# Moving the second batch's GELUs ahead of the attention's exponentials, and reordering the set-up by group

### What does this kernel compute?

```python
x = x + tanh(g_xattn[0]) * L0_xattn(layernorm(x), ctx)   # attention on 77 context rows, relu
x = x + tanh(g_ffn[0])   * L0_ffn(layernorm(x))          # quantised feed-forward, hidden 1024
x = x + tanh(g_xattn[1]) * L1_xattn(layernorm(x), ctx)   # causal attention, then context attention, MLP
x = x + tanh(g_ffn[1])   * L1_ffn(layernorm(x))          # 8 experts, top 2

def L0_ffn(x):
    h = layernorm(x) * ln1_g + ln1_b
    h = bitlinear(h, w1, b1)         # rows rounded to 8-bit codes, weights to -1, 0, 1
    h = gelu(h)                      # exact
    h = layernorm(h) * ln2_g + ln2_b # over 1024
    return bitlinear(h, w2, b2)
```

### What was edited?

The second batch's eight GELUs all come before the first exponential of the attention of batch 0, four beside the transposes and queries and four beside the values. Their outputs and the per-row scalars get a place for each row. Means and reciprocal roots are computed for four rows at once. The rest of each row is put between the score tiles. In stage A, batch 0's groups go ahead of batch 1's and of the weight scale's work on each engine. The core of the diff:

```diff
-        y2 = y2_v.rearrange("p (u h) -> p u h", u=2)
+        y2_more = [y2_v, y2_more_v, h_v[:, 0:2 * H], h_v[:, 2 * H:4 * H]]
+        def y2_row(t):
+            held = y2_v if t < TB else y2_more[(t - TB) // 2]
+            return held[:, (t % 2) * H:(t % 2 + 1) * H]
@@ GpSimd
-            for g in range(GB):
-                a_add_b2(g)
+            pool.wait_ge(b1_high, 2)
+            pool.tensor_tensor(b1_parts[:, 2, :], b1_rest[:], b1_parts[:, 1, :], ALU.subtract).then_inc(b1_left, 1)
             for g in range(GB):
                 a_codes(g)
             for g in range(GB, NG):
                 a_rsqrt(g, 1.0 + LN_EPS, LN_EPS ** 2, 1)
-            for g in range(GB, NG):
+            for g in range(NG):
                 a_add_b2(g)
...
+            hidden_rstd(TB, G)
+            row_codes(TB)
+            row_codes(TB + 1)
+            hidden_rstd(TB + G, G)
+            for t in range(TB + 2, NT):
                 row_codes(t)
@@ ScalarE, set-up
             for g in range(GB):
                 a_copy_hT(g)
+            for g in range(GB):
+                a_exponential(g)
+            for g in range(GB):
+                a_copy(g, "pT", lambda c: probsT[:, g, :], 1, a_pT)
...            (sums of |w1| and |w2|)
+            for g in range(GB):
+                a_relu_of(g)
+            su_copy(4)
             for g in range(GB, NG):
                 a_copy_hT(g)
@@ ScalarE, woven part
+            gelu(TB)
+            gelu(TB + 1)
             c_copy_nT(0, 0)
+            gelu(TB + 2)
             c_copy_nT(0, 1)
+            gelu(TB + 3)
+            for k in range(DC * GB):
+                square(TB + k)
+                c_copy_qm(0, k)
...
+            for i in range(G):
+                gelu(TB + G + i)
+                c_copy_vp(0, G + i)
+                if i == 2:
+                    scale_row(TB)
...
+            for i in range(1, TB):
+                c_exponential(0, i)
+                c_copy_pT(0, i)
+                if i < TB - 1:
+                    copy_q2T(TB + i)
+                if i in (2, 3):
+                    scale_row(TB + 2 + i)
+                elif i in (5, 6):
+                    scale_row(TB + 1 + i)
@@ VectorE
             c_moments_of(0, 0)
+            a_round(2)
+            a_inverses(TB, G)
             finish(TB - 2)
             finish(TB - 1)
             dve.drain()
             c_moments_of(0, 1)
             c_normalise(0, 0)
             c_normalise(0, 1)
-            a_round(2)
+            start_rows(TB, G)
             a_round(3)
-            a_inverses(1)
+            a_inverses(TB + G, G)
...
+            centre(TB)
+            hidden_row(TB)
+            hidden_row(TB + 1)
+            start_rows(TB + G, G)
+            hidden_row(TB + 2)
+            c_tile(0, 0)
+            hidden_row(TB + 3)
+            for i in range(1, TB):
+                c_tile(0, i)
+                finish(TB + i - 1)
+                if i in (2, 3):
+                    hidden_row(TB + 2 + i)
+                elif i in (5, 6):
+                    hidden_row(TB + 1 + i)
@@ TensorE, set-up
+            for g in range(GB):
+                a_probsT(g)
+            for g in range(GB):
+                a_attention(g)
+            su_step(4)
             for g in range(GB, NG):
                 a_transposes(g)
@@ TensorE, woven part
+            pe.wait_ge(f_fin, TB)
+            codes_transposed(GB, bank16(7)).then_inc(a_qT_psum, 1)
+            pe.wait_ge(a_qT, GB + 1)
+            inverse_transposed(bank16(7), 2, TB, G)
+            first_layer(TB)
+            first_layer(TB + 1)
+            c_transposes(0, 0)
+            first_layer(TB + 2)
+            c_transposes(0, 1)
+            first_layer(TB + 3)
+            c_queries(0, 0)
+            c_queries(0, 1)
+            for i in range(G):
+                c_values(0, i)
+            codes_transposed(GB + 1, bank16(7)).then_inc(a_qT_psum, 1)
...
+            for i in range(G):
+                first_layer(TB + G + i)
+                c_values(0, G + i)
+            pe.wait_ge(c_vp, TB)
+            c_score(0, 0)
+            transposes(TB)
+            for i in range(TB):
+                c_tile(0, i)
+                if i < TB - 1:
+                    second_layer(TB + i)
+            transposes(NT - 1)
+            second_layer(NT - 1)
```

More of the change, by code:

```diff
@@ L180, in gated_blocks_kernel @@
         top, total, sx1 = (v.rearrange("p (g j) -> p g j", g=NG) for v in small_v[3:6])
-        wscale, wscale_inv, wscale_127, ysum, ysq, neg_mean, rstd2, vmax, sx2, outscale, w_abs, w_sum = (
-            v[:, 0:2] for v in small_v[6:18])
+        wscale, wscale_inv, wscale_127, w_abs, w_sum = (v[:, 0:2] for v in small_v[6:11])
+        ysum, ysq, neg_mean, rstd2, vmax, sx2, outscale = small_v[11:18]
         graw, minus_magic = small_v[18][:, 0:4], small_v[18][:, 8:9]
@@ L414, in fill, with __init__, use @@
                 return self.bank(*which), self.full[n % self.size]
-        a_ring = Ring("a_ring", 0, 6, (("hT", 2), ("scores", 1), ("pT", 1), ("att", 2), ("qT", 1)), NG)
+        class OrderedRing(Ring):
+            def __init__(self, name, first, size, order):
+                self.first, self.size, self.order = first, size, order
+                self.full = [sem(f"{name}_full{k}") for k in range(size)]
+                self.read = [sem(f"{name}_read{k}") for k in range(size)]
+            def use(self, turn, g, what, half=0):
+                return self.order.index((what, g, half))
+        A_SIZES = {"hT": 2, "scores": 1, "pT": 1, "att": 2, "qT": 1}
+        A_ORDER = [(what, g, half) for what, g in (
+            ("hT", 0), ("hT", 1), ("scores", 0), ("scores", 1), ("pT", 0), ("pT", 1), ("att", 0), ("att", 1),
+            ("hT", 2), ("hT", 3), ("scores", 2), ("scores", 3), ("pT", 2), ("pT", 3), ("att", 2), ("att", 3),
+            ("qT", 0), ("qT", 1)) for half in range(A_SIZES[what])]
+        a_ring = OrderedRing("a_ring", 0, 6, A_ORDER)
         D_STEPS = (("pT", 1), ("att", 2), ("nT", 2), ("pre", 2), ("ff", 2), ("n4T", 2), ("logits", 1))
@@ L639, in a_codes, with hidden_rstd @@
                 pool.tensor_scalar(q1[:, g, :, :], h1[:, g, :, :], -MAGIC, 1.0, ALU.add, ALU.mult).then_inc(a_q, 1)
[L641 to L644, removed]
+            def hidden_rstd(t, rows=1):
+                pool.wait_ge(f_sq, t + rows)
+                rsqrt(rstd2[:, t:t + rows], ysq[:, t:t + rows], 1.0 / H, LN_EPS, minus_half[:, 0:rows], f_rstd)
             def row_codes(t):
@@ L648, in row_codes @@
                 pool.wait_ge(f_scaled, t + 1)
+                if t >= TB + 2:
+                    pool.wait_ge(f_qT_psum, t - 1)
                 pool.tensor_scalar(q2[:, u, :], v2[:, u, :], -MAGIC, 1.0, ALU.add, ALU.mult).then_inc(f_q, 1)
@@ L672, in _ @@
                     hidden_rstd(t + 2)
[L675 to L682, removed]
+            c_rsqrt(0, 0)
+            a_codes(GB)
+            c_rsqrt(0, 1)
+            a_codes(GB + 1)
+            hidden_rstd(TB, G)
[3 more added lines that the diff above has]
+            for t in range(TB + 2, NT):
                 row_codes(t)
@@ L872, in copy_inverse, with copy_inverse_of, b1_part @@
                                ).then_inc(a_inverseT, 1)
+            def copy_inverse_of(g):
+                act.wait_ge(a_inverseT_psum, g - GB + 2)
+                act.activation(inverseT[:, g * G * P:(g + 1) * G * P], bank16(7)[0:9, 0:G * P], ACT.Copy
+                               ).then_inc(a_inverseT, 1)
+            def b1_part(k, src):
+                act.activation(b1_parts[:, k, :], src, ACT.Copy).then_inc(b1_high, 1)
+            su_copy(0)
+            su_copy(1)
             act.wait_ge(in_gates, 32)
             act.activation(gates[:], graw, ACT.Tanh).then_inc(gates_made, 1)
-            su_copy(0)
-            su_copy(1)
+            act.wait_ge(in_b1, 16)
+            b1_part(0, b1_s[:])
             su_copy(3)
@@ L888, in _ @@
             act.drain().then_inc(su_abs, 1)
+            for g in range(GB):
+                a_relu_of(g)
+            su_copy(4)
             for g in range(GB, NG):
                 a_copy_hT(g)
-            su_copy(4)
-            for g in range(NG):
-                a_exponential(g)
             act.wait_ge(b1_left, 1)
[L895 to L901, removed]
+            b1_part(1, b1_rest[:])
             for n, (w_s, t_s) in enumerate(((w1_s, t1_s), (w2_s, t2_s))):
@@ L905, in _ @@
                                bias=minus_magic).then_inc(su_tern, 1)
+            for g in range(GB, NG):
+                a_exponential(g)
+            for g in range(GB, NG):
+                a_copy(g, "pT", lambda c: probsT[:, g, :], 1, a_pT)
             for n in range(15, 19):
@@ L917, in gelu @@
             def gelu(t):
-                u = t % 2
                 act.wait_ge(f_hidden, t + 1)
-                act.activation(y2[:, u, :], hidden_banks(t).rearrange("p a n -> p (a n)"),
+                act.activation(y2_row(t), hidden_banks(t).rearrange("p a n -> p (a n)"),
```

(205 more changed lines are left out.)

62 lines of the change are left out of this document (12 added, 50 removed).

### What did one profiled run look like?

The page is one execution under the profiler, slowest core; times in us unless marked ns, Lnnn a source line. Parts: engine busy times, 40 slices in busy tenths (PEclk is TensorE's granted clock), DMA queues, the critical chain, the costliest instruction groups (busy, mean ns, idle before and its releaser), DMA issues.

```text
span 786.1 us, 13707 instructions
## 1 busy us (share of the span) xinstructions
PE 575.8 (73%) x4080; PEld 409.5 (52%) x4136; DVE 513.1 (65%) x1196; ACT 312.1 (40%) x640; POOL 310.0 (39%) x275
## 2 busy tenths in 40 slices
PE   4686664687789475697682735657999999999991
PEld 2665232453455253465461424436777878787760
DVE  3559599733655699748989776882555556565650
ACT  2455686256687431221341312202433443433430
POOL 2243443200111156784634434231445445445431
PEclk9857676696999578699775865557999999999996
DMA  8500000000000003231232013221222322222314
GB/s 275 171 27 29 0 1 0 1 0 1 0 1 0 1 19 116 80 125 36 81 134 80 28 54 107 57 98 52 44 42 42 53 42 43 46 47 43 52 24 125
DMA packets 33045, 42.81 MB, mean 54 GB/s; under 512 B 5382, under 2 KB 29162, under 8 KB 32971
## 3 DMA queue, kind: packets, MB, share of 16 engines
q1 hardware_dynamic: 25515, 31.90, 12.3%
q0 software_dynamic: 7488, 10.39, 8.3%
HBM read 32.88 MB, written 11.47 MB: 56 GB/s over the span
## 4 chain that ended last, share of the span: by engine, by line
PE 45%; DVE 25%; issue 9%; DVEq 7%; ACT 6%; POOL 3%; DMA 2%; SPq 1%; POOLq 1%; ACTq 1%
PE ps L2202 14%; PE ps L2210 7%; PE ps L1749 7%; PE ps L2212 5%; PE ps L1997 4%; DVE acc L1392 3%; DVE stats L1152 3%; DVE EWS L1305 2%; DVE acc L1383 2%; DVE EWS L1309 1%; DVE acc L1160 1%; DMA res<-in_x_dram 1%; DVE EWS L1295 1%; ACT L980 1%; PE ps L2186 1%
## 5 line engine op out<-in xcount | busy, mean ns | idle before, releaser
L2202 PE MATMUL ps<-xT,EWS 128*128 128x128 bf16 x1872 | 159.2, 223 | 5.6 <-DVE xT L1660 4.3
L2202 PEld LDWEIGHTS ps<-xT,EWS 128*128 x1872 | 132.1, 99 | 43.3 <-issue 8.3
L1131 ACT ACTIVATE hid<-ps,expert_b 128x128 f32<-128x128 f32 x312 | 84.7, 382 | 109.6 <-PE ps L2202 109.5
L778 POOL DMA_INDIRECT sum_rows<-rows_out,dst_now x39 | 69.3, 1777 | 113.9 <-DVE src_now L1670 84.2
L2210 PE MATMUL ps<-EWS,hid 128*128 x263 | 100.0, 383 | 1.9 <-DVE hid L1679 1.6
L2212 PE MATMUL ps<-EWS,hid 128*128 x312 | 85.5, 274 | 3.8 <-issue 1.2
L1660 DVE COPY xT<-ps 128x512 bf16<-128x512 bf16 x39 | 16.5, 423 | 78.8 <-PE ps L2186 78.8
L769 POOL DMA_INDIRECT rows_in<-split_rows,src_now x39 | 41.6, 1067 | 34.3 <-DVE src_now L1670 23.6
L589 POOL TENSOR_SCALAR rstd<-moments 128x4 f32<-128x4 f32 x28 | 6.7, 238 | 113.2 <-DVEq L1156 113.0
L1392 DVE SCALAR_TENSOR_TENSOR acc<-acc,rstd,beta_s 128x256 f32<-128x256 f32 x48 | 49.3, 1085 | 1.1 <-issue 0.3
L1679 DVE TENSOR_TENSOR hid<-hid 128x1024 bf16<-128x1024 f32 x39 | 47.9, 1229 | 2.9
(11 more groups left out here) (276 smaller groups left out, 1237.1 us busy)
## 6 DMA issues: line engine op xcount, KB each, us to landing
stage_in<-in_L_ffn_W_dram SPq DMA_DIRECT2D x32, 512.0 KB, 3.3
res<-in_x_dram SPq DMA_DIRECT2D x4, 512.0 KB, 9.2
split_rows<-EWS SPq DMA_DIRECT2D x4, 512.0 KB, 4.6
sum_rows<-res SPq DMA_DIRECT2D x4, 512.0 KB, 3.8
EWS<-in_L_ffn_w_dram SPq DMA_DIRECT2D x1, 1024.0 KB, 10.5
stage_in<-in_L_ffn_w_dram SPq DMA_DIRECT2D x1, 1024.0 KB, 12.6
rows_in<-split_rows,src_now POOLq DMA_INDIRECT x39, 2.8
sum_rows<-rows_out,dst_now POOLq DMA_INDIRECT x39, 3.8
```

The costliest lines, as they stand in the source:

```text
L778: pool.indirect_dma_start(out=sum_rows, out_offset=bass.IndirectOffsetOnAxis(ap=dst_now[:, u:u + 1], axis=0), in_=rows_out[:, u, :], in_of ...
L1131: last = act.activation(hid[:, v, m * P:(m + 1) * P], bank(2 + 2 * v + m // 4)[:, (m % 4) * P:(m % 4 + 1) * P], ACT.Gelu_apprx_tanh, bias= ...
L2202: last = pe.matmul(dst, lhsT, rhs, start=(n == 0), stop=(n == len(terms) - 1))
```

### What were the times without the change?

| what | value |
|---|---|
| median of 3 runs | 788.71 us (787.38 to 789.22) |
| profiled execution | 787.81 us, its span 786.1 us |
| granted TensorE clock, mean | 0.816 |
| TensorE busy | 575.8 us (73%) |
| VectorE busy | 513.1 us (65%) |
| ScalarE busy | 312.1 us (40%) |
| GpSimd busy | 310.0 us (39%) |

### What happened to the run time?

Run time went down by 3.1%.

The changed kernel takes 764.19 us (median of 4 runs, 761.87 to 764.41) against 788.05 us (4 runs beside it): a ratio of 0.969, 95% interval 0.9666 to 0.9714.

The account below looks back on a forecast made before the run. The prediction took ScalarE to set the pace where the change acts, with its table swaps. 788.7 - 12 - 20 + 16 + 4 + 8 - 5 = 779.7, rounded to 779.5 us, range 768 to 792.

Parts of the forecast that it names:

- The swaps: Attention tiles: only one table swap is kept, about 19 us of ScalarE work goes, not all on the path; -12 us.
- The GELUs and first layers out of the tile loop and the last two rows off the tail: Woven part: eight GELUs and first layers leave the loop, two last rows no longer run alone after it; -20 us.
- The dearer head: Before the attention: eight first layers one at a time, 3.5 us each, +16 us; VectorE's rows 10 and 11, +8 us.
- Four more rows between later score tiles: Later attention tiles: four more rows delay the next maximum; -1 to +5 us, taken as 0.
- Rounding group 2 before the last finishes: End of the first batch's feed-forward: VectorE rounds group 2 before finishing the last two rows; +4 us.
- The set-up: Set-up: the first batch's groups run ahead, but the weight transposes still come last; -5 us with a wide error.
- The strongest way to slower: Head and four tiles: TensorE idles 10 us more than counted, set-up gives nothing; 794 us; chance of slower 0.21.

### Why the direction was right and the size was not

The kernel went from 788.1 to 764.2 us, -23.9 us, where 779.5 us (768 to 792) had been forecast. Measured alone, the new set-up order gives -11.6 us and the new woven part -10.7 us. So the set-up is about half of the gain; the first batch's groups go ahead of the second's on every engine, and the first row of the feed-forward starts 11.3 us earlier. The main cause inside the woven part is that ScalarE no longer swaps its function table twice a tile: with the second batch's GELUs turned into a function that needs no swap, and every instruction left in its old place, the kernel gained 13.8 us; with fourteen table loads put back into the new order, by seven one-column GELUs of 0.20 us, it lost 16.3 us. The remaining moves of the woven part nearly cancel: a longer head against shorter tiles and almost no tail. Two terms of the forecast failed, both too small: the set-up (-5 us forecast, -11.6 measured) and the work moved out of the tile loop and the tail (-20 forecast, about -29 measured). Point by point:

- **The swaps, forecast -12 us, measured -13.8.** Right, and right in that not all of their 19.2 us was on the path: one load of the pair ran partly beside TensorE. The forecast counted half a microsecond of that load in each of seven tiles; the chain of the kernel before has it in four only. TensorE's wait for exponentials in the tiles fell from 14.6 to 4.8 us. Where they stand decides, not how busy ScalarE is. In the new order it is busy for 25.1 of 59.3 us, and fourteen loads still cost 16.3 us, because each pair falls between the arrival of the transposed codes and the exponential on which TensorE waits. The Trainium skill, "ScalarE: Activation LUTs", section "What ACT_TABLE_LOAD costs", gives 1283 ns for the load and 2.66 us for a switch with its drain. The trace agrees on the load (1283 ns mean of sixteen). No drain is seen beside it: the load begins 0.01 us after the scaling ahead of it, and the exponential 0.02 us after the load's end (188.16 and 1.28 against 189.46). A load cost 13.8 / 15 = 0.92 us of the kernel's time, and with the inserted GELUs 16.3 / 14 = 1.16 us, so the measurement decides.

- **The GELUs and first layers out of the tile loop and the last two rows off the tail, forecast -20 us together, measured about -29.** This is the step of the woven part that was mis-sized. The tiles became 27.6 us shorter; less the 13.4 us that the tiles lost by the missing swaps alone (84.8 to 71.4 us), 14.2 us are left. In them TensorE is busy 9.8 us less than in the loop without swaps (53.5 against 63.3; 12.9 us of first layers are gone, second layers of two more rows came in), and idle 4.4 us less (3.7 against 8.1). The tail went from 17.05 to 2.16 us, -14.9. Of the 22 us from 250 to 272 that the forecast took for the two rows alone, the first 5.6 belong to the last attention tile. The whole tail went, not a part of it: with the last two rows put back behind the attention the kernel lost 12.6 of the 23.9 us, and the tiles gained only 1.4 us. The rows are cheap inside the loop, since VectorE was busy for 33.4 of 59.3 us there.

- **The dearer head, forecast +16 us for first layers one at a time and +8 us for VectorE's rows 10 and 11, measured +25.3 together.** Right in size. From the last finish of batch 0 to the first exponential the head takes 50.96 us instead of 25.62: TensorE is busy for 15.4 us more (36.48 against 21.06), of which the first layers' matmuls are 15.0, and idle for 9.9 us more. A first layer with its GELU took 4.15 us the first time and about 2.9 us the other times, where 3.5 had been forecast. Most of the idle time is a single wait of 7.9 us for the first exponential. The forecast laid it to VectorE, and VectorE did work off row 10 before it took the first row maximum, ready at 186.65 us. But the wait ended with ScalarE, which the forecast had left out: its four squares, one row's scaling and the table load ran until 189.44 us, 2.8 us longer. That the size came out in spite of it is in part luck.

- **Four more rows between later score tiles, forecast -1 to +5 us and counted as nothing, measured as waits 1.4 us.** Right. VectorE's rows of tiles 12 and 13 stand on the chain from 199.9 to 211.9 us, but TensorE waited for an exponential there only once, for 1.4 us.

- **Rounding group 2 before the last finishes, forecast +4 us, measured +2.8** (from the last row's maximum to the last finish 11.7 us instead of 8.9). The other 1.9 us of batch 0's +4.7 were not foreseen: its rows take 43.9 instead of 42.1 us. They go with the granted clock rather than with the change. Over the eight traces of this case these rows took 42.1 us in the two where the clock was 0.66 and 0.70, and 43.9 us in the six where it was 0.50 to 0.54, one of them that of a kernel in which only GpSimd's part of the bias had moved.

- **The set-up, forecast -5 us, measured -11.6 alone.** This term was off by the largest factor. The forecast took the weights' transposes at the end of stage A as a floor. They were not one: all that stands behind them moves with them, and the first matmul of a first layer starts at 72.80 instead of 85.22 us. What had held the set-up up were VectorE's waits behind the other batch's work. VectorE waited 7.06 us for the weights' scale and 6.83 us for group 0's attention; it now adds group 0's attention to the stream at 32.58 instead of 47.61 us. Of those 15.0 us 11.3 reach the feed-forward's first row. In the kernel before GpSimd waited 15.5 us for a part of the bias. That wait, which looked like the blocker, was not the cause: moved away alone it changed nothing (788.56 against 788.62 us). Which engine's new order brings the gain was not tried. The four b2 additions, which now stand together behind the codes, 10.4 us on GpSimd, end at 81.9 us, and the first row's reciprocal root begins at 81.96 though the square was ready at 80.8, so about a microsecond of the gain is lost there.

- **The strongest way to slower**, TensorE idle at the head and in four tiles and nothing from the set-up, 794 us, did not come about: the idle head did, within the +24 us counted for it, but after it TensorE waits for an exponential only once more in the whole tile loop (9.3 us in all, 7.9 of them ahead of the first tile), and the set-up gave 11.6 us.

What stays open: added up by stretch from the trace of the full change (+4.7, +25.3, -27.6, -14.9), the woven part is worth 12.5 us, and alone it gained 10.7 (9.0 to 13.9 by its interval), so a gap is not shown. Its profiled run, the longest of its four, had a head 5.3 us longer than that of the full change with the same work, at a granted clock of 0.74 instead of 0.83. In two other kernels with this head and the new set-up it took 51.1 us at 0.83 and 53.1 us at 0.79. Its length thus varies with the clock where the set-up is the same; whether the old set-up adds to it was not tested.

### What carries over to other kernels?

Before costing a reordering, mark four or five events that both orders have, and price each stretch by itself; the sum of two busy times says little. A table swap is worth removing if it stands between a producer's last word and the instruction that the busiest engine waits for, even on an engine that idles half the time. Look for work that runs alone behind a loop: here a tail of 17 us shrank to 2, and the loop that took its rows in grew by 1.4 us.

### What did the runs show of the hardware?

TensorE's granted clock rose at different times in runs of the same instructions. In the set-up stretch from 20 to 40 us it was 0.93 in the changed kernel and 0.50 in the kernel with the new set-up alone, whose set-up is the same; the first row of the feed-forward began at 82.89 and 86.08 us. In two more kernels with this set-up it was 0.83 and 0.74, and the row began at 82.96 and 83.72 us. The stretch in the changed kernel (start and end, us, then busy us of TensorE, its weight loads, VectorE, ScalarE and GpSimd, clock, DMA share, GB/s):

```profile
20.00:40.00 20.00, 14.55 (x96) 13.02 (x95) 15.03 (x44) 12.42 (x22) 6.86 (x7) 0.93 0.50 163
```

and in the kernel with the new set-up alone, with fewer matmuls in more busy time:

```profile
20.00:40.00 20.00, 18.78 (x74) 16.89 (x73) 12.08 (x40) 11.00 (x21) 4.95 (x6) 0.50 0.50 163
```

In the head of the woven part it left 0.50 (1.2 GHz) some 10 to 15 us after the last `finish` of batch 0 in one kernel and 20 to 25 us after it in another. The Trainium skill, "TensorE: Matmul & The Clock Gate", Part 1, says that how many matmuls run at the slow clock at a kernel's start varies from run to run of the same kernel. These traces show such a spread inside the kernel, between kernels that run the same instructions there, and the stretches concerned differ by 3 to 5 us.
